# Inverting the softmax sums on GpSimd, as a power of minus one, instead of on VectorE

## The chip, the cores and the metric

One core of a Trainium2 chip runs the whole program. The metric is the device time of one execution in microseconds, the median over the runs shown. Five engines work side by side, each with its own queue in order: TensorE (matmuls), VectorE, ScalarE, GpSimd and SyncE (transfers). They wait for each other through semaphores.

## What is computed

The reference is one layer of a language model on 8 sequences of 1,024 tokens with 512 features: a token embedding, causal attention with 16 heads, and a layer of 32 experts of which each token uses 6, with a shared expert beside them. The change touches the attention's normalisation alone:

```python
S = jnp.where(delta < 0, -jnp.inf, S) + decay
C = jax.nn.softmax(S, axis=-1)
attn = jnp.einsum('hij,hjd->hid', C, V)
attn = attn.reshape(B, H, T, HD).transpose(0, 2, 1, 3).reshape(B, T, D)
return attn @ o_w.T + o_b
```

The kernel forms the exponentials, sums them over the keys, and divides the attended values by the sums only at the end: it inverts the sums (`sum_inv`) and multiplies the heads (`attn_t`) by the result.

## The kernel before

Three stages follow each other: embedding (to about 310 us), attention (to about 3,250 us, with the routing and the shared expert of the batch before worked in as its "tail"), and the experts. Attention goes over 8 batches of 4 head groups, 32 steps `s`; each step works on 128 partitions (4 heads of 32) and has 12 positions `m`, 0 to 11. The first four positions belong to the first half of the queries (`half` 0), the other eight to the second (`half` 1). The first batch and the last stand outside a loop over the six between; the tail belongs to steps of every batch but the first, so to 28.

The order on each engine is written out by hand, by position. In one position TensorE computes the scores (L1598), the values of the position before (L1621), the row scores of the next step (L1574), and "dense" work through a single PSUM bank, `ps_dense`: projections, the sums of the exponentials (L1630, at m = 1 for half 1 of the step before, at m = 5 for half 0), and in the tail the router, the shared expert's products and its `down` (L1673). ScalarE takes the exponentials (L1064) and copies the sums out of PSUM into `sum_inv` (L1083). VectorE takes the row maxima of the next step from PSUM (L1234), adds the narrowest groups of exponentials (m = 3 and 11, L1225, `add_narrow`), and in the tail normalises, routes and gates: the choice of experts (L1306 to L1324), the gate's products and clamp (L1402 to L1406, the second at m = 10), and `find_places` (from L1335), which frees `ps_dense` for `down`. GpSimd adds the wide groups of exponentials (L979, `add_probs`, at m = 1, 2 and 5 to 10), issues 12 scatters a step in the tail (L990), and multiplies the heads by the inverted sums (L986, `multiply_heads`): half 1 of the step before at m = 5, half 0 at m = 10.

The inversion is VectorE's `reciprocal` at L1249 (`invert_sums`), in four pieces of 128 columns for each half: half 1 at m = 1, 1, 4, 4, half 0 at m = 6, 8, 8, 9. Each waits for ScalarE's copy (`use.free`) and counts up `sums_inverted`, on which GpSimd waits in L985.

Who waits for what follows: the scores of m (L1596) wait for the row maxima of the position before; `out_project` (L1637) waits for the multiplied heads of all four groups; VectorE's narrow addition waits for GpSimd's addition in front of it (`added`); ScalarE's copy of the next sums waits for the multiplication that last read the tile (L1081).

Of the kernel before, what the change touches and what calls it, by code (L numbers as in the profile page):

```python
# [25 lines left out]
ALU = mybir.AluOpType  # L26
# [4 lines left out]
P = 128  # L31
# [5 lines left out]
G = H * HD // P  # L37
# [4 lines left out]
HALF = T // 2  # L42
# [18 lines left out]
def wait_apart(eng, sem, value, passed):  # L61

    wait_from_1(eng, sem, value)
    eng.sem_inc(passed, 1)  # L64
# [456 lines left out]
FINAL = G * NB  # L521
# [23 lines left out]
SOFT_PLUS_AT = {True: 6, False: 6}  # L545
ROOT_AT = {True: 7, False: 8}
LATE_SUMS_AT, LATE_MAXIMA_AT, EARLY_SUMS_AT, EARLY_MAXIMA_AT = (1, A), (2, A), (5, A), (5, B)
PIECES = 4
LATE_INVERT, EARLY_INVERT = (1, 1, 4, 4), (6, 8, 8, 9)
LATE_MULTIPLY, EARLY_MULTIPLY = 5, 10  # L550
PRODUCT_AT = {True: (7, 10), False: (9, 11)}
N_PROLOGUE = 2 * N_PROJ + 1
# [93 lines left out]
def attend(nc, io, dram, common):  # L646
    with ExitStack() as ctx:
        def sb(name, shape, dt=F32):
            return ctx.enter_context(nc.sbuf_tensor("a_" + name, shape, dt))
# [14 lines left out]
        ident, ident_b = sb("ident", [P, P]), sb("ident_b", [P, P], BF16)  # L664
        ones_b = sb("ones_b", [P, P], BF16)
        ones = sb("ones", [P, HD])
        before_b, mask_b = sb("before_b", [P, P], BF16), sb("mask_b", [P, P], BF16)
        experts_row = sb("experts_row", [P, E])
        token = sb("token", [P, 2])
# [9 lines left out]
        sum_inv = [sb(f"sum_inv{half}", [P, HALF]) for half in range(2)]  # L679
# [13 lines left out]
        size, plus, soft_w, soft_ln, soft, score = (  # L693
            sb(n, [P, 2, E]) for n in ("size", "plus", "soft_w", "soft_ln", "soft", "score"))
        soft_e, ranked, chosen = size, soft, soft_ln
        top, top_f = sb("top", [P, 2, 8]), sb("top_f", [P, 2, 8])
        is_top = sb("is_top", [P, 2, TOPK, E], BF16)
        at_top = gate_up[0][:, 0:2 * TOPK * E].rearrange("p (j k e) -> p j k e", j=2, k=TOPK)
        place, over = sb("place", [P, 2, TOPK]), sb("over", [P, 2, TOPK])
# [96 lines left out]
        passed = sem("passed")  # L796
# [23 lines left out]
        def late(kind, arg, q=None):  # L820

            n = next(n for n, (k, a, u) in enumerate(LATE) if (k, a) == (kind, arg) and (q is None or u == q))
            k = n % LATE_BANKS
            return Use(ps_ring[k], late_full[k], late_free[k], n // LATE_BANKS)

        def dense(n):
            return Use(ps_dense, dense_full, dense_free, n)
# [125 lines left out]
        @block.gpsimd  # L953
        def _(pool):
            slot_rows = dram["slots"].rearrange("e c x -> (e c) x")
            pool.sem_inc(placed, 1)
            nc.gpsimd.memset(ones_b[:], 1.0)
            nc.gpsimd.memset(ones[:], 1.0)
            nc.gpsimd.memset(rows[1][:], 0.0)
            nc.gpsimd.memset(place_i[1][:], E * CAP)  # L960
            nc.gpsimd.memset(row_max[:], NEG)
            nc.gpsimd.memset(counts_b[:], 0.0).then_inc(consts_made, 1)
            pool.wait_ge(spare_in, 16)
            pool.wait_ge(consts_made, N_MADE)
            nc.gpsimd.tensor_copy(rows[1][0:SLOT_T, :, D], spare).then_inc(slots_made, 1)
            pool.wait_ge(slots_made, 1)

            def add_probs(st, m):

                half, j, i0, width = shape(m)  # L970
                if m not in WIDE:
                    return
                if j == 1:
                    pool.wait_ge(attended, N_GROUPS * st.s + m)
                at = slice(HALF - width, HALF)
                pool.wait_ge(exp_done, ITEMS * st.s + HG * (m + 1))
                wait_from_1(pool, added, len(WIDE) * st.s + WIDE.index(m))
                total_of = first_probs[half][:, :, at]
                nc.gpsimd.tensor_tensor(total_of, total_of, probs_of(m)[:, :, 0:width], ALU.add).then_inc(added, 1)  # L979

            def multiply_heads(s, g, half):

                heads = attn_t[:, g, half_cols(half)]
                pool.wait_ge(heads_taken, 2 * s + half + 1)
                pool.wait_ge(sums_inverted, PIECES * (2 * s + half + 1))  # L985
                nc.gpsimd.tensor_tensor(heads, heads, sum_inv[half][:], ALU.mult).then_inc(heads_done, 1)  # L986

            def scatter_one(place_i, rows, k):
                j, choice = k // TOPK, k % TOPK
                nc.gpsimd.indirect_dma_start(  # L990
                    slot_rows, bass.IndirectOffsetOnAxis(ap=place_i[:, j, choice:choice + 1], axis=0), rows[:, j, :],
                    None, bounds_check=E * CAP - 1, oob_is_err=False).then_inc(scattered, 16)

            def scatter_through(count):
                pool.wait_ge(scattered, FREE + SCATTERS * count)

            def step(st):
                for m in range(N_GROUPS):
                    if m == LATE_MULTIPLY and not st.first:
                        multiply_heads(st.s - 1, (st.g - 1) % G, 1)  # L1000
                    if m == EARLY_MULTIPLY:
                        multiply_heads(st.s, st.g, 0)
                    add_probs(st, m)
                    if st.t is None:
                        continue
                    x = QUARTERS * st.t + st.g
                    if m == 0:
                        scatter_through(x)
                        pool.wait_ge(slots_out, 16 * (E + 1))
                        pool.sem_inc(rows_free, 1)  # L1010
                    if m == 1:
                        wait_apart(pool, placed, x + 1, passed)
                    for k in range(2 * TOPK):
                        if m == 1 + k * (N_GROUPS - 1) // (2 * TOPK):
                            scatter_one(place_i[(st.g + 1) % 2], rows[(st.g + 1) % 2], k)

            scatter_one(place_i[1], rows[1], 0)
            for_batches(pool, step)
            scatter_through(LATE_X)
            pool.sem_inc(rows_free, 1)  # L1020
            multiply_heads(FINAL - 1, G - 1, 1)
            wait_apart(pool, placed, LATE_X + 1, passed)
            for k in range(2 * TOPK):
                scatter_one(place_i[1], rows[1], k)
            for q in range(QUARTERS):
                wait_apart(pool, placed, LATE_X + q + 2, passed)
                for k in range(2 * TOPK):
                    scatter_one(late_place_i[q], late_rows[q], k)
# [177 lines left out]
        def _(dve):  # L1206
# [35 lines left out]
                cols = max_cols[:, tiles, :].rearrange("p i (h d) -> p i h d", d=HD)[:, :, :, 0]  # L1242
                nc.vector.tensor_tensor(cols, row_max[:, tiles, :, 0], row_max[:, tiles, :, 1], ALU.max).then_inc(max_done, 1)

            def invert_sums(half, piece, use):

                cols = slice(piece * HALF // PIECES, (piece + 1) * HALF // PIECES)
                dve.wait_ge(use.free, use.n + 1)
                nc.vector.reciprocal(sum_inv[half][:, cols], sum_inv[half][:, cols]).then_inc(sums_inverted, 1)  # L1249

            def add_residual(t, i, use):
                dve.wait_ge(residual_in[i % 2], 16 * (NT // 2 * t + i // 2 + 1))
                dve.wait_ge(use.full, use.n + 1)
# [192 lines left out]
            def step(st):  # L1446
                norm = chain = None
                if st.t is not None:
                    x = QUARTERS * st.t + st.g
                    norm, chain = Chain(dve, norm_step, x * NORM_STEPS), Chain(dve, tail_step, x * TAIL_STEPS)  # L1450
                for m in range(N_GROUPS):
                    if m == 0:
                        maxima(st.s, 1)
                    if m == HALF_GROUPS and st.rows:
                        maxima(st.s + 1, 0)
                    take_dense(st, m, A, chain)
                    take_dense(st, m, B, chain)
                    if st.t is not None:
                        tail_events(st, m, 0, norm, chain)
                    if st.rows:  # L1460
                        row_maxima(st.s + 1, m)
                    if m in NARROW:
                        add_narrow(st, m)
                    for piece in range(PIECES):
                        if m == LATE_INVERT[piece] and not st.first:
                            invert_sums(1, piece, dense(st.number("sums", 1)))
                        if m == EARLY_INVERT[piece]:
                            invert_sums(0, piece, dense(st.number("sums", 0)))
                    if st.t is not None:
                        tail_events(st, m, 1, norm, chain)  # L1470
                    take_dense(st, m, C, chain)
                if st.t is not None:
                    assert (norm.n, chain.n) == (NORM_STEPS, TAIL_STEPS), (norm.n, chain.n)
# [23 lines left out]
            chain = Chain(dve, late_step, 0)  # L1497
            add_late(1, late("out", 1))
            add_late(0, late("out", 0))
            invert_sums(1, 0, late("sums", 1))  # L1500
            invert_sums(1, 1, late("sums", 1))
            late_stats(1, chain)
            invert_sums(1, 2, late("sums", 1))
            add_late(2, late("out", 2))
            invert_sums(1, 3, late("sums", 1))
            late_stats(0, chain)
            add_late(3, late("out", 3))
            late_stats(3, chain)
# [552 lines left out]
```

## Time and profile before

| | us |
|---|---|
| time, median of 2 runs | 3521.68 (3517.07 to 3526.29) |
| span of the profiled execution | 3573.7 |
| TensorE busy | 3211.0 (90%) |
| VectorE busy | 2111.2 (59%) |
| GpSimd busy | 1669.2 (47%) |
| ScalarE busy | 1218.6 (34%) |
| reciprocals of the sums (L1249), 256 | 229.7 |
| GpSimd's wait for them ahead of L986 | 483.5 |

The busy times come from one execution under the profiler, which is 1.5% longer than the median of the runs. PE is TensorE, DVE VectorE, ACT ScalarE, POOL GpSimd. A busy share says how full a queue is and not which engine sets the time; that is read from who waits for whom.

### The profile page before, as it was taken

Reading aid. Unit: us, or ns where it says so; the run is one execution under the profiler, and the core shown is the slowest. Engines: PE = TensorE matmul, PEld = TensorE weight load, DVE = VectorE, ACT = ScalarE, POOL = GpSimd, SP = SyncE. Lnnn points to the kernel's source line nnn. Section 1 sums busy time; section 2 is a strip of 40 time slices with the busy share of each in tenths; the row PEclk is TensorE's granted clock in tenths of the full one; section 3 lists DMA queues with packets and bytes.
Section 4 is the critical chain, followed back from the end, with each engine's and each line's share of the span. In section 5 each row is a group of like instructions: output and inputs, shape, how many; then the busy total and the mean of one; then the engine's idle time right before and its main releaser. Section 6 shows DMA issues by size and latency. Waiting matters only on the chain. (4 is left out here: it accounts for less than half of the span.)

```text
span 3573.7 us, 61644 instructions
## 1 busy us (share of the span) xinstructions
PE 3211.0 (90%) x20366; PEld 1661.6 (46%) x20366; DVE 2111.2 (59%) x5862; ACT 1218.6 (34%) x2823; POOL 1669.2 (47%) x924
## 2 busy tenths in 40 slices
PE   4567999999999999999999999999999998787997
PEld 2333434444444444444444444444444444355775
DVE  6853344466646664666466646664666467655655
ACT  3661333333333332333233323333333233311111
POOL 5740345355435553555355535553555356543332
PEclk8878999999999999999999999999999998878999
DMA  5872300112121101010101010101010100206996
GB/s 178 307 267 63 108 31 1 45 48 79 52 75 34 37 14 57 16 37 13 55 19 37 13 55 19 37 13 55 19 37 13 54 19 13 77 1 184 258 256 146
DMA packets 123825, 253.64 MB, mean 71 GB/s; under 512 B 38844, under 2 KB 41532, under 8 KB 121072
## 3 DMA queue, kind: packets, MB, share of 16 engines
q1 hardware_dynamic: 79168, 200.36, 16.8%
q0 software_dynamic: 44048, 49.26, 5.4%
q8 instruction: 169, 2.77, 0.3%
q14 instruction: 152, 1.25, 0.1%
q10 hardware_dynamic: 288, 0.00, 0.0%
HBM read 144.61 MB, written 202.16 MB: 97 GB/s over the span
## 5 line engine op out<-in xcount | busy, mean ns | idle before, releaser
L979 POOL TENSOR_TENSOR a_first_probs<-a_first_probs,a_probs 128x2048 f32<-128x2048 f32 (+2 forms) x256 | 950.3, 3712 | 936.8 <-ACT a_probs L1064 845.1
L1234 DVE CUSTOM_DVE_ANT_0 a_unused<-a_ps_ring,a_work 128x512 bf16<-128x512 f32 (+3 forms) x1536 | 779.1, 555 | 818.1 <-PE a_ps_ring L1574 814.0
L1064 ACT ACTIVATE a_probs<-a_ps_ring 128x512 f32<-128x512 f32 (+3 forms) x1280 | 508.4, 473 | 373.5 <-PE a_ps_ring L1608 266.8
L1598 PE MATMUL a_ps_ring<-a_k_t,a_q_t 32*128 32x512 f32 (+3 forms) x3072 | 434.1, 535 | 87.3 <-DVE a_row_max L1234 64.3
L1574 PE MATMUL a_ps_ring<-a_q_t,a_k_t 32*128 32x512 f32 (+3 forms) x3072 | 389.1, 545 | 14.5 <-DVE a_row_max L1234 12.5
L990 POOL DMA_INDIRECT d_slots<-a_rows,a_place_i x349 | 347.1, 994 | 78.8 <-issue 70.7
L986 POOL TENSOR_TENSOR a_attn_t<-a_attn_t,a_sum_inv 128x512 f32<-128x512 f32 x64 | 81.9, 1280 | 483.6 <-DVE a_sum_inv L1249 483.5
L1598 PEld LDWEIGHTS a_ps_ring<-a_k_t,a_q_t 32*128 32x128 f32 x3072 | 153.8, 184 | 288.2 <-issue 128.3
L1574 PEld LDWEIGHTS a_ps_ring<-a_q_t,a_k_t 32*128 32x128 f32 x3072 | 144.0, 188 | 281.8 <-issue 255.4
L1621 PE MATMUL a_ps_heads<-a_probs,a_values 128*32 128x512 f32 (+3 forms) x2560 | 265.6, 488 | 0.0
L1562 PE MATMUL a_ps_dense<-a_work,a_q_w 128*128 128x512 f32 x512 | 242.0, 616 | 16.4 <-PEq L142 7.5
L1558 PEld LDWEIGHTS a_ps_dense<-a_v_w,a_work 128*128 128x128 f32 x2048 | 234.4, 192 | 37.1 <-issue 36.2
L1562 PE MATMUL a_ps_dense<-a_work,a_k_w 128*128 128x512 f32 x512 | 237.8, 607 | 12.0 <-ACT a_rows_t L1099 9.1
L1558 PE MATMUL a_ps_dense<-a_v_w,a_work 128*128 128x128 f32 x2048 | 246.5, 279 | 1.6 <-ACT a_k_t L1044 0.9
L1064 ACT ACTIVATE a_first_probs<-a_ps_ring 128x512 f32<-128x512 f32 x256 | 135.8, 606 | 322.5 <-PE a_ps_ring L1608 299.5
L1249 DVE RECIPROCAL a_sum_inv<-a_sum_inv 128x128 f32<-128x128 f32 x256 | 229.7, 928 | 1.8 <-ACT a_sum_inv L1083 1.8
L1641 PE MATMUL a_ps_dense<-a_o_w,a_attn_t 128*128 128x512 f32 x448 | 209.7, 611 | 5.2 <-issue 4.0
L1973 POOL DMA_INDIRECT out<-x_y,x_index x64 | 90.5, 1414 | 232.4 <-DMA out<-x_y,x_index 115.7
L1673 PE MATMUL a_ps_dense<-a_sd,a_inner_t 128*128 128x512 f32 x224 | 151.6, 813 | 47.5 <-DVE a_gate_up L1335 42.4
L1602 PE MATMUL a_ps_ring<-a_row_shift,a_key_shift 5*128 5x512 bf16 (+3 forms) x1536 | 166.1, 328 | 0.0
L1562 PEld LDWEIGHTS a_ps_dense<-a_work,a_q_w 128*128 128x128 f32 x512 | 94.1, 194 | 145.4 <-issue 116.4
L1562 PEld LDWEIGHTS a_ps_dense<-a_work,a_k_w 128*128 128x128 f32 x512 | 92.4, 190 | 135.3 <-issue 116.5
(284 smaller groups left out, 4364.4 us busy)
## 6 DMA issues: line engine op xcount, KB each, us to landing
d_hidden<-e_hidden SPq DMA_DIRECT2D x7, 2048.0 KB, 8.2
d_normed_t<-e_normed_t SPq DMA_DIRECT2D x7, 2048.0 KB, 12.2
a_work<-d_normed_t SPq DMA_DIRECT2D x7, 2048.0 KB
a_hidden<-d_hidden SPq DMA_DIRECT2D x56, 256.0 KB, 2.8
out<-a_hidden SPq DMA_DIRECT2D x56, 256.0 KB
d_slots<-a_rows SPq DMA_DIRECT2D x32, 408.8 KB, 5.9
x_rows<-d_slots SPq DMA_DIRECT2D x32, 408.8 KB
x_w_gate<-w_gate SPq DMA_DIRECT2D x16, 512.0 KB
```

Source lines behind the costliest of these rows:

```text
L979: nc.gpsimd.tensor_tensor(total_of, total_of, probs_of(m)[:, :, 0:width], ALU.add).then_inc(added, 1)
L990: nc.gpsimd.indirect_dma_start(slot_rows, bass.IndirectOffsetOnAxis(ap=place_i[:, j, choice:choice + 1], axis=0), rows[:, j, :], None, bou ...
L1064: nc.scalar.activation(probs_of(m)[:, h, 0:width], score_bank(m, h)[:, 0:width], ACT.Exp).then_inc(exp_done, 1)
L1234: nc.vector.tensor_tensor_reduce(unused[:, (HG * k + h) % N_UNUSED, 0:width], row_bank(k, h)[:, 0:width], decay[:, at:at + width], 1.0, NE ...
L1249: nc.vector.reciprocal(sum_inv[half][:, cols], sum_inv[half][:, cols]).then_inc(sums_inverted, 1)
L1558: mm = nc.tensor.matmul(use.bank[:, t * P:(t + 1) * P], normed_t[:, c, tile * P:(tile + 1) * P], w[:, c, g * P:(g + 1) * P], start=(c == 0 ...
L1562: mm = nc.tensor.matmul(use.bank[:], w[:, c, g * P:(g + 1) * P], normed_t[:, c, half_cols(half)], start=(c == 0), stop=(c == DC - 1))
L1574: nc.tensor.matmul(row_bank(k, h)[:, 0:width], k_t[g][dims, i * P:(i + 1) * P], q_t[g][dims, j0:j0 + width], start=True, stop=True).then_i ...
L1598: nc.tensor.matmul(score_bank(m, h)[:, 0:width], q_t[st.g][dims, j * P:(j + 1) * P], k_t[st.g][dims, i0:i0 + width], start=True, stop=False)
L1602: mm = nc.tensor.matmul(score_bank(m, h)[:, 0:width], key_shift[dims, j * P:(j + 1) * P], row_shift[st.g % 2][dims, i0:i0 + width], start= ...
L1621: mm = nc.tensor.matmul(ps_heads[dims, at], values[g][:, j, dims], probs_of(m)[:, h, 0:width], start=(j == 0), stop=(j == last_j))
L1641: mm = nc.tensor.matmul(use.bank[:], attn_t[:, g, i * P:(i + 1) * P], o_w[:, g, :], start=(g == 0), stop=(g == G - 1))
```

## The change

VectorE's reciprocals go. GpSimd raises the sums to the power minus one, one operation for the 512 columns of a half, in place, directly ahead of its multiplication, and waits for its own power in between. Positions 5 and 10 stay. The exponent is a tile of one column, filled once by a memset and read by broadcast; an unused tile is made smaller to make room.

```diff
-PIECES = 4
-LATE_INVERT, EARLY_INVERT = (1, 1, 4, 4), (6, 8, 8, 9)
 LATE_MULTIPLY, EARLY_MULTIPLY = 5, 10
...
+        minus_one = sb("minus_one", [P, 1])
...
-        top, top_f = sb("top", [P, 2, 8]), sb("top_f", [P, 2, 8])
+        top, top_f = sb("top", [P, 2, 8]), sb("top_f", [P, 2, 1])
...
+            nc.gpsimd.memset(minus_one[:], -1.0)
...
-            def multiply_heads(s, g, half):
+            def multiply_heads(s, g, half, use):

                 heads = attn_t[:, g, half_cols(half)]
                 pool.wait_ge(heads_taken, 2 * s + half + 1)
-                pool.wait_ge(sums_inverted, PIECES * (2 * s + half + 1))
+                wait_apart(pool, use.free, use.n + 1, passed)
+                nc.gpsimd.tensor_tensor(sum_inv[half][:], sum_inv[half][:], minus_one[:].broadcast_to((P, HALF)), ALU.pow).then_inc(sums_inverted, 1)
+                pool.wait_ge(sums_inverted, 2 * s + half + 1)
                 nc.gpsimd.tensor_tensor(heads, heads, sum_inv[half][:], ALU.mult).then_inc(heads_done, 1)
...
-            def invert_sums(half, piece, use):
-
-                cols = slice(piece * HALF // PIECES, (piece + 1) * HALF // PIECES)
-                dve.wait_ge(use.free, use.n + 1)
-                nc.vector.reciprocal(sum_inv[half][:, cols], sum_inv[half][:, cols]).then_inc(sums_inverted, 1)
-
...
-                    for piece in range(PIECES):
-                        if m == LATE_INVERT[piece] and not st.first:
-                            invert_sums(1, piece, dense(st.number("sums", 1)))
-                        if m == EARLY_INVERT[piece]:
-                            invert_sums(0, piece, dense(st.number("sums", 0)))
```

The calls of `multiply_heads` hand over the use of the bank that held the sums, and the four `invert_sums` behind the loop go too.

## Rows read from the trace of the kernel before

**Rows 1.** Windows view of the attention loop: busy times, granted clock.
```profile
core 0: us, PE busy (x) PEld busy (x) DVE busy (x) ACT busy (x) POOL busy (x), PEclk, DMA share, GB/s
640.00:3112.00 2472.00, 2319.39 (x15629) 1126.53 (x15628) 1530.34 (x4444) 879.57 (x2133) 1235.40 (x616) 0.96 0.11 37
```

**Rows 2.** TensorE's waits, 640 to 3,112 us: total us, times, longest.
```profile
PE a_ps_ring L1598 <- DVE a_row_max L1234: 50.9, 45, 5.1
PE a_ps_dense L1673 <- DVE a_gate_up L1335: 42.4, 25, 2.5
```

**Rows 3.** Costliest groups: count, busy us, mean ns, idle before and who ended it.
```profile
L986 POOL TENSOR_TENSOR a_attn_t<-a_attn_t,a_sum_inv 128x512 f32<-128x512 f32 x64 | 81.9, 1280 | 483.6 <-DVE a_sum_inv L1249 483.5
...
L1249 DVE RECIPROCAL a_sum_inv<-a_sum_inv 128x128 f32<-128x128 f32 x256 | 229.7, 928 | 1.8 <-ACT a_sum_inv L1083 1.8
```

**Rows 4.** The same columns, VectorE's groups with shapes kept apart.
```profile
L1395 DVE RECIPROCAL a_inner_t<-a_inner_t 128x256 f32<-128x256 f32 x56 | 96.4, 1721 | 0.0
...
L1404 DVE TENSOR_TENSOR a_inner_t<-a_gate_up,a_inner_t 128x256 f32<-128x256 f32 x56 | 23.8, 425 | 1.9
...
L1295 DVE TENSOR_TENSOR a_soft<-a_soft,a_soft_w 128x64 f32<-128x64 f32 x28 | 6.3, 225 | 1.0
```

**Rows 5.** Two lines of the gate: shortest, median and longest ns.
```profile
L1402 DVE TENSOR_TENSOR a_inner_t<-a_gate_up,a_inner_t x56: 412/446/3449, 702.6 to 3108.9; 128x256 f32<-128x256 f32 x56
...
L1406 DVE TENSOR_SCALAR a_inner_t<-a_inner_t x56: 293/294/5089, 703.5 to 3109.9; 128x256 f32<-128x256 f32 x56
```

**Rows 6.** Timeline near 3,092 us, VectorE and GpSimd: start, duration, instruction, idle before.
```profile
3091.71 5.09 DVE L1406 TENSOR_SCALAR a_inner_t<-a_inner_t 128x256 f32<-128x256 f32 x1
...
3092.09 4.54 POOL L979 TENSOR_TENSOR a_first_probs<-a_first_probs,a_probs 128x2048 f32<-128x2048 f32 x1
```

**Rows 7.** Timeline of GpSimd at m = 10 of a step with g = 2.
```profile
1606.09 1.31 POOL L986 TENSOR_TENSOR a_attn_t<-a_attn_t,a_sum_inv 128x512 f32<-128x512 f32 x1
1607.76 2.35 POOL L979 TENSOR_TENSOR a_first_probs<-a_first_probs,a_probs 128x1024 f32<-128x1024 f32 x1 [0.36 <-ACT a_probs L1064]
```

**Rows 8.** Timeline of VectorE at m = 10 and 11 of that step.
```profile
1610.49 0.42 DVE L1402 TENSOR_TENSOR a_inner_t<-a_gate_up,a_inner_t 128x256 f32<-128x256 f32 x1
...
1613.06 0.56 DVE L1335 TENSOR_TENSOR a_gate_up<-a_is_top,a_ps_dense 128x384 f32<-128x384 bf16 x1 [1.37 <-remote]
...
1621.72 0.69 DVE L1225 TENSOR_TENSOR a_first_probs<-a_first_probs,a_probs 128x512 f32<-128x512 f32 x1
```

**Rows 9.** Timeline of TensorE at `down` of that step.
```profile
1613.75 3.78 PE L1673 MATMUL a_ps_dense<-a_sd,a_inner_t 128*128 128x512 f32 x4 [2.44 <-DVE a_gate_up L1335]
```

**Rows 10.** GpSimd's last scatter ahead of m = 5, VectorE's deadline, for g = 0 to 3.
```profile
1371.36 0.98 POOL L990 DMA_INDIRECT d_slots<-a_rows,a_place_i  x1 [0.30 <-issue]
...
1382.52 0.69 DVE L1225 TENSOR_TENSOR a_first_probs<-a_first_probs,a_probs 128x512 f32<-128x512 f32 x1
...
1480.88 0.98 POOL L990 DMA_INDIRECT d_slots<-a_rows,a_place_i  x1 [2.91 <-issue]
...
1485.78 0.69 DVE L1234 CUSTOM_DVE_ANT_0 a_unused<-a_ps_ring,a_work 128x512 bf16<-128x512 f32 x1 [3.66 <-PE a_ps_ring L1574]
...
1557.44 0.98 POOL L990 DMA_INDIRECT d_slots<-a_rows,a_place_i  x1 [0.30 <-issue]
...
1569.27 0.69 DVE L1234 CUSTOM_DVE_ANT_0 a_unused<-a_ps_ring,a_work 128x512 bf16<-128x512 f32 x1 [7.41 <-PE a_ps_ring L1574]
...
1644.81 0.98 POOL L990 DMA_INDIRECT d_slots<-a_rows,a_place_i  x1 [0.30 <-issue]
...
1652.32 0.69 DVE L1234 CUSTOM_DVE_ANT_0 a_unused<-a_ps_ring,a_work 128x512 bf16<-128x512 f32 x1 [2.51 <-PE a_ps_ring L1574]
```

**Rows 11.** First batch, m = 10 and 11: GpSimd's wide addition, VectorE's narrow one behind.
```profile
479.53 2.34 POOL L979 TENSOR_TENSOR a_first_probs<-a_first_probs,a_probs 128x1024 f32<-128x1024 f32 x1
...
486.27 0.69 DVE L1225 TENSOR_TENSOR a_first_probs<-a_first_probs,a_probs 128x512 f32<-128x512 f32 x1
```

**Rows 12.** Windows view behind TensorE's wait at `down`, columns as in rows 1.
```profile
1613.50:1618.00 4.50, 4.25 (x8) 1.70 (x12) 2.62 (x16) 0.00 (x0) 0.00 (x0) 0.50 0.00 0
```

More of the change, by code:

```diff
@@ L999, in step @@
                     if m == LATE_MULTIPLY and not st.first:
-                        multiply_heads(st.s - 1, (st.g - 1) % G, 1)
+                        multiply_heads(st.s - 1, (st.g - 1) % G, 1, dense(st.number("sums", 1)))
                     if m == EARLY_MULTIPLY:
-                        multiply_heads(st.s, st.g, 0)
+                        multiply_heads(st.s, st.g, 0, dense(st.number("sums", 0)))
                     add_probs(st, m)
@@ L1020, in _ @@
             pool.sem_inc(rows_free, 1)
-            multiply_heads(FINAL - 1, G - 1, 1)
+            multiply_heads(FINAL - 1, G - 1, 1, late("sums", 1))
             wait_apart(pool, placed, LATE_X + 1, passed)
@@ L1499, in _ @@
             add_late(0, late("out", 0))
-            invert_sums(1, 0, late("sums", 1))
-            invert_sums(1, 1, late("sums", 1))
             late_stats(1, chain)
-            invert_sums(1, 2, late("sums", 1))
             add_late(2, late("out", 2))
-            invert_sums(1, 3, late("sums", 1))
             late_stats(0, chain)
```

## The prediction

> **What bounds it.** I read the windows view first, then the waits, then the timelines of one batch, engine by engine. In the attention loop, 2,472 of the 3,574 us, TensorE is busy 94% of the time at a granted clock of 0.96 [rows 1]: whatever shortens or lengthens the time must show as TensorE waiting. The reader should see in the waits how little there is to win: in that loop TensorE waited 50.9 us for VectorE's row maxima and 42.4 us for the product at L1335 [rows 2], 93 us or 2.6% together. VectorE is late only in the last third of a step, and that is the one place where the reciprocals left out could give something back. GpSimd waits for them now and delays nobody.
>
> **What is removed and added.** VectorE loses 256 reciprocals of 928 ns, 229.7 us. GpSimd gets 64 powers of 128x512 in front of its 64 multiplications of the same shape [rows 3]. One more memset at the start costs nothing: it lies among others, long before the loop. The unused tile that shrinks changes no instruction. Of waits, the reciprocals' wait for ScalarE's eviction moves to GpSimd, and GpSimd now waits for its own power ahead of the multiplication. So everything queued behind on GpSimd comes later by one power, P, less what it waits today: the wide additions, the scatters, and through `added` VectorE's narrow addition.
>
> **The price of a power.** The trace has no power on any engine. Below, it cannot be cheaper than the multiplication of the same shape, 1.28 us [rows 3]. For the rest I scale by VectorE's rows. A reciprocal grows by (1721 - 928) / 128 = 6.2 ns a column, a product by (425 - 225) / 192 = 1.04 ns [rows 3, 4], a ratio of 6. On GpSimd a function of that kind would be 6 x 1.28 = 7.6 us. A power with an arbitrary exponent is a logarithm, a product and an exponential. With each function as dear as one reciprocal, P = 7.6 + 1.3 + 7.6 = 16.5 us (an estimate); with each as dear as two, 31.7 us, my upper end. I take 16.5: a power lies nearer to two such functions than to one product. Bounds 1.28 and 31.7.
>
> **Does a running power hold VectorE?** This decides what P costs. VectorE's clamp at L1406, 0.29 us in the median [rows 5], was issued at 3091.71 and took 5.09 us. GpSimd's addition began at 3092.09 and took 4.54; the two ended within 0.2 us of each other [rows 6]. So the clamp stood still until GpSimd's instruction had ended, and the product at L1402, 0.45 us in the median, once took 3.45 [rows 5]. The Trainium skill, "SBUF — State Buffer", section "Who interferes with whom", says that a VectorE instruction with two SBUF inputs and a GpSimd instruction that reads SBUF exclude each other for the whole instruction. The trace agrees with it for the additions, 5.09 us for an operation of 0.29; by that rule a power holds VectorE for all of P and the sum is the one below, without it that of the first rival. I take it that a power holds VectorE as an addition does; operations with an operand in PSUM (the row maxima) go on.
>
> **The early half (m = 10).** The power starts where the multiplication starts today, 1606.09 in the step shown [rows 7]. VectorE reaches the gate's products at L1402 soon after, at 1610.49 today [rows 8] and somewhat earlier without its reciprocals; they have both inputs in SBUF and stand until the power ends. TensorE's `down` waits for find_places (L1335), which stands behind them on VectorE. From L1402 to TensorE's restart at 1613.75 it is 3.26 us today [rows 8, 9], of which 1.37 us was a wait that would be over by then: 1.9 us. In between GpSimd's multiplication gets its turn, 1.3 us, and perhaps the addition behind it, 2.35 us [rows 7]. So TensorE restarts 3.2 to 5.5 us after the power, at 1609.3 + P to 1611.6 + P, against 1613.75: a loss of P - 4.5 to P - 2.1, middle P - 3.3. At 16.5 that is 13.2 us, in the 28 steps with a tail 370 us. Nothing covers it, since TensorE's queue is in order. VectorE's narrow addition, at 1621.72 today [rows 8], then comes after the wide one in any case.
>
> **The late half (m = 5).** Here GpSimd is free early. The power starts when the last scatter before it ends, 0.98 us after the starts shown [rows 10]. Caught behind it are the narrow addition (0.69 us [rows 8]) and the maxima of a few columns (0.22, as the small product [rows 4]; both together 0.91), and behind these the row maxima of m = 4, for which TensorE's scores wait. Step by step of a batch, the power may last: g = 0, until the narrow addition at 1382.52, behind which the normalising for TensorE's transposes follows, 1382.52 - 1372.34 = 10.2 us; g = 1, where the maxima alone are caught, until 1485.78 less 0.22, 3.7 us from 1481.86; g = 2, until 1569.27 less 0.91, 9.9 us from 1558.42; g = 3, until 1652.32 less 0.91, 5.6 us from 1645.79 [rows 10]. Beyond that TensorE slips one for one. At 16.5: 6.3 + 12.8 + 6.6 + 10.9 = 36.6 us a batch, in seven batches 256 us.
>
> **The first batch** has no tail. The wide addition of m = 10 ended at 481.87, its reader started at 486.27 [rows 11], so a power costs P - 4.4 = 12.1 us, four times: 48 us. Its three late halves I take at the mean of the four above, 9.2 us: 27 us.
>
> **The clock.** After a wait of 2.44 us [rows 9], TensorE ran 4.5 us at a granted clock of 0.50, the lower of its two levels (1.2 of 2.4 GHz), busy 4.25 us [rows 12]: half of that, 2.1 us, is lost. The early halves pay it today; a stall in each of the 31 late halves adds 31 x 2.1 = 65 us.
>
> **The sum.** 370 + 256 + 48 + 27 + 65 = 766 us. The reciprocals' gain is inside the first term (1613.75 is a start that they delayed). The last half, behind the loop, I leave at nothing; it could cost up to P once. The profiled execution has a span of 3573.7 us, the runs' median is 3521.7, 1.5% less; the addition stands on either: 4,340 us as a span, 3521.7 + 766 = 4,288 as a time.
>
> **Rivals.**
> Port free: a power reads its operands quickly and VectorE is not held while it computes. Then only GpSimd's queue is late. The wide addition of m = 10 ended at 1610.11 and its reader comes at 1621.72 [rows 7, 8], 11.6 us to spare: 4.9 us in 28 steps, 137, and 48 in the first batch; late halves end in time. 3,707 us. Against it: what the clamp did [rows 5, 6].
> A quick power, 1.3 to 5.3 us: the early half loses at most 2.0 us a step, 56 us, the late halves 11. From 3,522 to 3,589 us, no difference to speak of. For it only the lower bound.
> The other side: the power is over before VectorE reaches the gate, so under about 3 us, and the wide addition behind doesn't catch the gate either. Then the waits for VectorE go, 93 us [rows 2], and with them the half clock, 28 x 2.1 = 59: at most 3,370 us. Against it: at P = 1.3 the addition of 2.35 us still runs when the gate comes.
> A dear power, above 31.7 us: beyond that each microsecond costs 28 + 28 + 7 = 63 us, so 45 us would give 6,090.
>
> **Chances and range.** Forecast (VectorE held, power between 5.3 and 31.7 us) 0.58; port free 0.10; quick power 0.12; faster 0.06; dear power 0.14. For the forecast's own range: at 6 us, 28 x 2.7 + 7 x 2.7 + 4 x 1.6 and some 10 for the clock, 110 us, 3,630; at 31.7, 28 x 28.4 + 7 x 97.4 + 4 x 27.3 + 3 x 24.4 + 65 = 1,724 us, 5,246. The range given takes in the quick power and leaves out the other side and the dear power, 0.20: 3,515 to 5,250. Two per cent is about what a measurement of this kernel can tell from no change; by that, slower 0.82 (forecast, port free, dear power), same 0.12, faster 0.06.
>
> **What would show it.** The mean time of the power on GpSimd is P: right between 13 and 20 us, else the sum follows by 63 us for each. VectorE's products at L1402 should have a mean of many microseconds where the median is 0.45 now, and the narrow addition at L1225, 0.69 now, likewise in late halves. TensorE should wait for VectorE twice a step, at L1673 and at L1598, in all some 700 us, with granted clock below 0.9 in the loop. Wrong would be: L1402 at its old time while GpSimd computes (the port is free), or a power of a few microseconds.

## The result, and the profile after

The changed kernel took 7,942.82 us (median of two runs, 7,940.92 to 7,944.72) against 3,521.68 before: a ratio of 2.252, interval 2.245 to 2.258. The forecast was 4,288 us, its range 3,515 to 5,250. The direction was right, the size far off: 4,421 us were lost where 766 had been worked out, 69.1 us for each of 64 powers.

The page of the changed kernel: its span, the busy times, and two rows of the span in 40 slices.

```profile
span 7939.1 us, 61453 instructions
...
PE 3381.0 (43%) x20366; PEld 1740.0 (22%) x20366; DVE 1988.4 (25%) x5606; ACT 1215.5 (15%) x2823; POOL 6913.0 (87%) x989
...
PE   5733344334533443344434433444344434432289
...
POOL 6299998999899998999899999999989999999832
```

GpSimd's busy time rose from 1,669 to 6,913 us. Its row stands at 8 and 9 through the attention stage while TensorE's stands at 3 and 4. The bound has changed engines.

The costliest groups of the page, columns as in [rows 3]:

```profile
L986 POOL TENSOR_TENSOR a_sum_inv<-a_sum_inv,a_minus_one 128x512 f32<-128x512 f32 x64 | 5245.6, 81963 | 2.6 <-ACT a_attn_t L1079 1.8
L979 POOL TENSOR_TENSOR a_first_probs<-a_first_probs,a_probs 128x2048 f32<-128x2048 f32 (+2 forms) x256 | 947.8, 3702 | 546.5 <-ACT a_probs L1066 423.2
```

One power takes 82.0 us, 64 times the multiplication of [rows 3] and five times my estimate. The 64 powers, 5,245.6 us, account for the growth of GpSimd's busy time.

The windows view of the attention loop, columns as in [rows 1], and TensorE's waits over the whole span, columns as in [rows 2]:

```profile
640.00:7400.00 6760.00, 2630.71 (x16672) 1267.13 (x16672) 1491.09 (x4442) 931.29 (x2258) 6254.15 (x695) 0.68 0.04 14
```

```profile
PE a_ps_ring L1561 <- ACT a_probs L1066: 1426.1, 23, 65.9
PE a_ps_dense L1549 <- DVE a_hidden L1406: 931.1, 13, 74.6
PE a_ps_ring L1585 <- DVE a_row_max L1236: 776.4, 81, 74.8
PE a_ps_dense L1628 <- POOL a_attn_t L988: 453.6, 8, 74.8
PE a_ps_dense L1628 <- DVE a_hidden L1406: 430.9, 6, 72.3
```

These five sum to 4,018 us; in the kernel before, the two largest waits of the loop made 93 [rows 2]. The longest single waits in these rows are 66 to 75 us: one power, less some slack. In the trace each of the 64 powers stops TensorE once, for 54 to 78 us, 66 in the mean. In the loop TensorE is busy 39% of the time, at a granted clock of 0.68 (0.96 in [rows 1]); over the span it is busy 170 us longer than before, with the same matmuls. That is the share of the loss that can lie in the clock.

How a power reaches TensorE is read from the timeline of one early half (start, duration, instruction, idle before and its releaser), GpSimd, VectorE and TensorE in order of time:

```profile
3974.50 81.96 POOL L986 TENSOR_TENSOR a_sum_inv<-a_sum_inv,a_minus_one 128x512 f32<-128x512 f32 x1
...
3981.93 0.42 DVE L1398 TENSOR_TENSOR a_inner_t<-a_gate_up,a_inner_t 128x256 f32<-128x256 f32 x1
3982.38 0.43 DVE L1400 TENSOR_TENSOR a_inner_t<-a_gate_up,a_inner_t 128x256 f32<-128x256 f32 x1
3982.84 0.29 DVE L1402 TENSOR_SCALAR a_inner_t<-a_inner_t 128x256 f32<-128x256 f32 x1
...
4056.54 1.26 POOL L988 TENSOR_TENSOR a_attn_t<-a_attn_t,a_sum_inv 128x512 f32<-128x512 f32 x1
4057.76 2.33 POOL L979 TENSOR_TENSOR a_first_probs<-a_first_probs,a_probs 128x1024 f32<-128x1024 f32 x1
...
4060.59 0.69 DVE L1227 TENSOR_TENSOR a_first_probs<-a_first_probs,a_probs 128x512 f32<-128x512 f32 x1 [69.41 <-POOL a_first_probs L979]
4061.20 0.68 DVE L1406 TENSOR_TENSOR a_hidden<-a_ps_dense,a_hidden 128x512 f32<-128x512 f32 x1
...
4061.94 5.54 PE L1549 MATMUL a_ps_dense<-a_work,a_q_w 128*128 128x512 f32 x8 [69.58 <-DVE a_hidden L1406]
```

Two things are to be seen. The gate's products and clamp (L1402 to L1406 before, L1398 to L1402 here) run at 0.42, 0.43 and 0.29 us while the power runs, 7 to 9 us after its start: VectorE is not held. It is so in all 28 steps with a tail: the 28 first products that lie inside a power took 0.42 us each. (Over all 56 the mean of this line is 2.19 us, since 21 others ran beside wide additions and took 3.9 to 5.3 us. The mean alone would have looked like the forecast's sign.)

And the stall comes through the queues: VectorE's narrow addition waits 69.4 us for GpSimd's wide one (L979), which stands behind the power; the next addition to `hidden`, which frees `ps_dense`, stands behind the narrow addition; TensorE's projection waits for that.

In a late half, here the one before, the power delays the multiplied heads:

```profile
3852.11 81.96 POOL L986 TENSOR_TENSOR a_sum_inv<-a_sum_inv,a_minus_one 128x512 f32<-128x512 f32 x1
3934.16 1.25 POOL L988 TENSOR_TENSOR a_attn_t<-a_attn_t,a_sum_inv 128x512 f32<-128x512 f32 x1
...
3935.46 5.63 PE L1628 MATMUL a_ps_dense<-a_o_w,a_attn_t 128*128 128x512 f32 x8 [54.13 <-POOL a_attn_t L988]
```

More often it delays the wide addition for which ScalarE's next exponentials wait, and TensorE behind these. The waits of the other engines, over the whole span:

```profile
DVE a_first_probs L1227 <- POOL a_first_probs L979: 1813.9, 26, 79.5
ACT a_probs L1066 <- POOL a_first_probs L979: 1610.9, 28, 75.1
```

### The profile page after: what moved, and what is told of

Same layout as the page of the kernel before. It is cut to its first block and busy times, and to the rows that moved or that the text cites. A ratio compares the mean times of both kernels' runs of the same rounds, so it can differ in the third digit from the quotient of the medians.

```text
span 7939.1 us, 61453 instructions
## 1 busy us (share of the span) xinstructions
PE 3381.0 (43%) x20366; PEld 1740.0 (22%) x20366; DVE 1988.4 (25%) x5606; ACT 1215.5 (15%) x2823; POOL 6913.0 (87%) x989
## 5 line engine op out<-in xcount | busy, mean ns | idle before, releaser
L986 POOL TENSOR_TENSOR a_sum_inv<-a_sum_inv,a_minus_one 128x512 f32<-128x512 f32 x64 | 5245.6, 81963 | 2.6 <-ACT a_attn_t L1079 1.8
L979 POOL TENSOR_TENSOR a_first_probs<-a_first_probs,a_probs 128x2048 f32<-128x2048 f32 (+2 forms) x256 | 947.8, 3702 | 546.5 <-ACT a_probs L1066 423.2
L1561 PE MATMUL a_ps_ring<-a_q_t,a_k_t 32*128 32x512 f32 (+3 forms) x3072 | 435.7, 568 | 1440.5 <-ACT a_probs L1066 1426.1
L1585 PE MATMUL a_ps_ring<-a_k_t,a_q_t 32*128 32x512 f32 (+3 forms) x3072 | 451.4, 542 | 876.7 <-DVE a_row_max L1236 776.4
L1549 PE MATMUL a_ps_dense<-a_work,a_q_w 128*128 128x512 f32 x512 | 269.8, 675 | 940.3 <-DVE a_hidden L1406 931.1
L1227 DVE TENSOR_TENSOR a_first_probs<-a_first_probs,a_probs 128x512 f32<-128x512 f32 x64 | 46.3, 723 | 2339.5 <-POOL a_first_probs L979 1813.9
L1628 PE MATMUL a_ps_dense<-a_o_w,a_attn_t 128*128 128x512 f32 x448 | 238.8, 682 | 885.2 <-POOL a_attn_t L988 453.6
L1549 PEld LDWEIGHTS a_ps_dense<-a_work,a_q_w 128*128 128x128 f32 x512 | 104.9, 216 | 1084.9 <-DVE a_hidden L1406 934.5
L1628 PEld LDWEIGHTS a_ps_dense<-a_o_w,a_attn_t 128*128 128x128 f32 x448 | 92.7, 218 | 1005.4 <-issue 516.2
L1545 PE MATMUL a_ps_dense<-a_v_w,a_work 128*128 128x128 f32 x2048 | 292.2, 310 | 1.6 <-ACT a_k_t L1046 0.9
L1545 PEld LDWEIGHTS a_ps_dense<-a_v_w,a_work 128*128 128x128 f32 x2048 | 280.1, 223 | 54.4 <-issue 53.6
L1549 PE MATMUL a_ps_dense<-a_work,a_k_w 128*128 128x512 f32 x512 | 237.6, 607 | 10.8 <-ACT a_rows_t L1101 9.1
L1046 ACT ACTIVATE a_q_t<-a_ps_dense,a_q_b 128x512 f32<-128x512 f32 x64 | 44.0, 688 | 1206.8 <-PE a_ps_dense L1549 1206.8
```

What stands on the lines that cost most here:

```text
L986: nc.gpsimd.tensor_tensor(sum_inv[half][:], sum_inv[half][:], minus_one[:].broadcast_to((P, HALF)), ALU.pow).then_inc(sums_inverted, 1)
L1545: mm = nc.tensor.matmul(use.bank[:, t * P:(t + 1) * P], normed_t[:, c, tile * P:(tile + 1) * P], w[:, c, g * P:(g + 1) * P], start=(c == 0 ...
L1549: mm = nc.tensor.matmul(use.bank[:], w[:, c, g * P:(g + 1) * P], normed_t[:, c, half_cols(half)], start=(c == 0), stop=(c == DC - 1))
L1561: nc.tensor.matmul(row_bank(k, h)[:, 0:width], k_t[g][dims, i * P:(i + 1) * P], q_t[g][dims, j0:j0 + width], start=True, stop=True).then_i ...
L1585: nc.tensor.matmul(score_bank(m, h)[:, 0:width], q_t[st.g][dims, j * P:(j + 1) * P], k_t[st.g][dims, i0:i0 + width], start=True, stop=False)
L1628: mm = nc.tensor.matmul(use.bank[:], attn_t[:, g, i * P:(i + 1) * P], o_w[:, g, :], start=(g == 0), stop=(g == G - 1))
```

## The experiments

The theory after the result: a power costs 82 us, doesn't hold VectorE, and stops TensorE only through GpSimd's queue, by its length less the slack that each half has (the queue theory, the port-free rival's mechanism). The runs bear it out for the long power; for the short ones they add two things, the clock and additions that arrive at another place. Its rival is the one forecast: VectorE stands while GpSimd's instruction runs. Each run has the kernel before beside it on the same chip, at 3,524 to 3,528 us; losses are differences to that.

**No inversion at all.** What do the reciprocals' removal and the multiplication alone bring?

```diff
-                nc.gpsimd.tensor_tensor(sum_inv[half][:], ..., ALU.pow).then_inc(sums_inverted, 1)
-                pool.wait_ge(sums_inverted, 2 * s + half + 1)
```

> The power is taken out of the changed kernel and nothing is put in its place: the sums are not inverted at all, and the heads are multiplied by them as they are. What is left is the gain of leaving out VectorE's 256 reciprocals, at a price of nothing. By the waits of before, VectorE delayed TensorE by 93 us in the loop, and a lower clock behind those waits cost up to 59 us more; if VectorE's lateness there came from the reciprocals, the time falls to between 3,370 and 3,450 us. If it came from the queue as a whole and from GpSimd's additions holding the gate, it stays within 1% of 3,522 us.

3,503.49 us, ratio 0.993 (0.991 to 0.996). All that any other place of the inversion could gain is 24 us. TensorE's waits here, from 640 to 3,050 us, answer to [rows 2]:

```profile
PE a_ps_ring L1583 <- DVE a_row_max L1234: 41.6, 51, 3.6
PE a_ps_dense L1658 <- DVE a_gate_up L1329: 27.9, 27, 1.1
```

The waits of 50.9 and 42.4 us shrink and don't go. The rival of the other side, which let both go, was too generous at 3,370.

**A power of about the length I had assumed**, over 103 of the 512 columns:

```diff
-                nc.gpsimd.tensor_tensor(sum_inv[half][:], sum_inv[half][:], minus_one[:].broadcast_to((P, HALF)), ALU.pow)
+                nc.gpsimd.tensor_tensor(sum_inv[half][:, 0:103], sum_inv[half][:, 0:103], minus_one[:].broadcast_to((P, 103)), ALU.pow)
```

> The power covers 103 of the 512 columns, the other sums are left as they are. If a power costs 82 us for 512 columns and by the column (0.160 us), it lasts 16.5 us, the price that the prediction assumed. Port theory (a power holds VectorE as an addition does): 4,288 us, the prediction's sum. Queue theory (VectorE goes on, only what stands behind the power on GpSimd is late): 3,707 us, the sum of the port-free rival, less what the reciprocals give back, 3,560 to 3,710 us.

3,925.48 us, ratio 1.114 (1.111 to 1.117), a loss of 398. The power's line in this kernel (shortest, median, longest ns, first and last start):

```profile
L986 POOL TENSOR_TENSOR a_sum_inv<-a_sum_inv,a_minus_one x64: 16789/16827/16843, 406.2 to 3473.1; 128x103 f32<-128x103 f32 x64
```

16.8 us for 103 columns is 0.163 us a column; 512 make 83.6 against 82.0 measured. The gate's first product stays at 0.42 us in the median and its longest is 3.9 us, no more than an addition explains. So even at my own price the forecast's sum is not met, and the port-free rival's 3,707 is not either. The power itself leaves VectorE alone, as that rival says, but 218 us more are lost than it reckons. On the page TensorE is busy 3,303.5 us, against 3,189.8 without an inversion, at a granted clock of 0.91 against 0.96: 114 us for which the rival had no term. The runs by halves, below, show more.

**Multiplications in place of the power**: 13 of 128x512, each waiting for the one before, by a column of ones.

```diff
-            nc.gpsimd.memset(minus_one[:], -1.0)
+            nc.gpsimd.memset(minus_one[:], 1.0)
...
-                nc.gpsimd.tensor_tensor(sum_inv[half][:], sum_inv[half][:], minus_one[:].broadcast_to((P, HALF)), ALU.pow)
-                pool.wait_ge(sums_inverted, 2 * s + half + 1)
+                for r in range(13):
+                    nc.gpsimd.tensor_tensor(sum_inv[half][:], ..., ALU.mult).then_inc(sums_inverted, 1)
+                    pool.wait_ge(sums_inverted, 13 * (2 * s + half) + r + 1)
```

> In the place of the power stand thirteen multiplications of the same 128x512 tile by the same broadcast column, now holding one, each waiting for the one before: 13 x 1.27 = 16.5 us and some gaps, so the length of the 103-column power, but with operands moving all the time. The sums are not inverted. If what spares VectorE is the broadcast operand, VectorE's products in the gate keep 0.42 us and the time is that of the 103-column power. If what spares it is that a power moves its operands rarely, the multiplications hold VectorE's products by up to 1.3 us each, and the time is 100 to 300 us above that of the 103-column power.

3,875.30 us, ratio 1.100 (1.097 to 1.103). The time is not above that of the 103 columns, as the expectation for holding had it, but the 13 last 14.8 us and not 16.5. One multiplication takes 1.04 us, so the broadcast operand is not what makes a power dear. And VectorE is held. The 13 on GpSimd and the gate's lines in this kernel, then the lines of the next one, whose power is a microsecond shorter:

```profile
1776.40 14.81 POOL L987 TENSOR_TENSOR a_sum_inv<-a_sum_inv,a_minus_one 128x512 f32<-128x512 f32 x13
...
L1399 DVE TENSOR_TENSOR a_inner_t<-a_gate_up,a_inner_t x56: 424/813/4299, 737.4 to 3394.2; 128x256 f32<-128x256 f32 x56
...
L1403 DVE TENSOR_SCALAR a_inner_t<-a_inner_t x56: 293/1011/5090, 738.3 to 3398.6; 128x256 f32<-128x256 f32 x56
```

```profile
L986 POOL TENSOR_TENSOR a_sum_inv<-a_sum_inv,a_minus_one x64: 13732/13775/13786, 403.9 to 3338.2; 128x84 f32<-128x84 f32 x64
...
L1398 DVE TENSOR_TENSOR a_inner_t<-a_gate_up,a_inner_t x56: 419/424/3880, 727.9 to 3311.7; 128x256 f32<-128x256 f32 x56
...
L1402 DVE TENSOR_SCALAR a_inner_t<-a_inner_t x56: 293/294/5154, 728.8 to 3316.1; 128x256 f32<-128x256 f32 x56
```

**A power of that length**, over 84 columns (the edit as for 103):

> One power over 84 of the 512 columns (the other sums stay un-inverted, so the output is not the reference's). At 0.1634 us a column it should last 13.7 us, exactly as long as the 13 chained multiplications that gave 3,875 us, while those held VectorE and a power, so far, did not. If only the lateness of GpSimd's queue counts, the time is the same, 3,860 to 3,890 us. If the holding of VectorE was part of the multiplications' price, the power is cheaper: from the 103 columns, 3,925 us less 3.1 us x 64 = 198, about 3,730 us (3,690 to 3,790). VectorE's gate product at 0.42 us in the median and its longest one at no more than an addition's 5.1 us.

3,789.86 us, ratio 1.076 (1.074 to 1.078), 85 us less than the multiplications: the upper edge of what holding's share foretold. But the two are not equally long, as the expectation took them to be: the 13 last 14.7 us from the first start to the last end in the mean (14.4 to 14.8), 0.95 us more than the power. At 44 us for each further microsecond (the table below) some 42 of the 85 us go with that, and some 43 are left for holding (an estimate). What tells the mechanism apart is the operations themselves. The medians of all 56 mix in those that ran elsewhere; the 27 first products beside the multiplications took 0.70 to 0.90 us, the second ones 1.14, the clamps 1.01. Beside a power of 13.8 us they took 0.42, 0.42 and 0.29. The lateness behind the power is the larger part, a loss of 265 us.

**The two halves apart**, with the full power. In one half the power, in the other VectorE's reciprocals as before:

```diff
-                pool.wait_ge(sums_inverted, PIECES * (2 * s + half + 1))
+                if half == 1:
+                    wait_apart(pool, use.free, use.n + 1, passed)
+                    nc.gpsimd.tensor_tensor(sum_inv[half][:], ..., ALU.pow).then_inc(sums_powered, 1)
+                    pool.wait_ge(sums_powered, s + 1)
+                else:
+                    pool.wait_ge(sums_inverted, PIECES * (s + 1))
```

This is the late half; for the early one the test reads `half == 0`.

> Power on GpSimd in the late halves alone (m = 5, 32 of 64); the early halves keep VectorE's four reciprocals. Queue theory: GpSimd starts the power some 16 us before its next addition is due, and ScalarE needs that addition only two positions later, 6 us more, so of 82 us some 60 to 66 show in each of 32: 5,440 to 5,630 us. Port theory would have VectorE's narrow addition at m = 3 last tens of us.

> The power in the early halves alone; the late halves keep VectorE's reciprocals. The late halves alone gave 5,594.9 us, a loss of 2,067 of the 4,421 us of the full change. If the halves don't overlap in their slack, the early ones bring the rest, 2,354 us: 5,880 us, or 73.6 us for each of 32 powers of 82, a slack of 8.4. With the 11.6 us of slack that the port-free rival gave the early half it is 70.4 x 32 = 2,250: 5,780 us. Below 5,700 the two halves would share one slack, and the full change would lose it only once.

5,594.91 us (late) and 5,862.36 (early), one run each: losses of 2,067 and 2,337 us, together 4,404 of the 4,421. The early half came nearer to a slack of 8.4 than to the 11.6 of the port-free rival. The halves add up; they share no slack. TensorE's largest waits, late halves alone and then early halves alone:

```profile
PE a_ps_ring L1584 <- ACT a_probs L1072: 1424.7, 23, 66.0
PE a_ps_dense L1651 <- POOL a_attn_t L994: 378.9, 7, 54.2
```

```profile
PE a_ps_dense L1572 <- DVE a_hidden L1420: 933.1, 13, 74.6
PE a_ps_ring L1608 <- DVE a_row_max L1242: 765.2, 73, 74.7
PE a_ps_dense L1651 <- DVE a_hidden L1420: 428.6, 6, 72.0
```

They are the five waits of the full change, sorted by cause: the late power stops TensorE through ScalarE's exponentials and the heads, the early one through VectorE's queue behind the narrow addition. A late power loses 2,067 / 32 = 64.6 us, a slack of 17.4; an early one 73.0, a slack of 9.0. These slacks are net of the clock: TensorE's stops themselves, 32 in each trace, are 61.0 and 71.6 us in the mean, and TensorE is busy 137 and 82 us longer than without an inversion (3,326.6 and 3,271.4 us against 3,189.8).

**The same with 103 columns**, to split the loss at my own price:

> The power over 103 columns, 16.8 us, in the early halves alone (the other sums of these halves stay un-inverted, so the output is not the reference's); the late halves keep VectorE's reciprocals. Three accounts of the loss of an early half: my prediction's (VectorE held) 16.8 - 3.3 = 13.5 us in 28 steps and 12.4 in four, 428 us; the port-free rival's, slack 11.6, 5.2 x 28 + 12.4 x 4 = 195 us; the slack of 9.0 us that the full power showed in these halves, 7.8 x 32 = 250 us. Beside 3,526 us that is 3,954, 3,721 and 3,776 us.

> The same power of 16.8 us in the late halves alone (the other sums of these halves stay un-inverted, so the output is not the reference's); the early halves keep the reciprocals. My prediction's account (VectorE held) gave 6.6 + 13.1 + 6.9 + 11.2 = 37.8 us a batch, some 290 us with the first and 65 for the clock: 3,880 us. The port-free rival and the mean slack of 17.4 us that the full power showed in these halves give no loss: 3,500 to 3,540 us. What the early and late runs don't explain of the 398 us of both is then the halves' slack being shared; if the late halves lose some 150 us, to about 3,675, their slack differs from step to step and the port-free rival's 'in time' was the error.

3,789.51 us (ratio 1.075, 1.073 to 1.077) and 3,649.75 (1.036, 1.033 to 1.038): 265 and 126 us, together 391 of 398. The early slack of 9.0 us holds at both lengths (251 expected by it). The late halves lose 3.9 us each although their mean slack exceeds the power. The trace of that run shows why, behind a power that ended at 770.23 (VectorE, GpSimd and TensorE in order of time):

```profile
776.65 5.31 DVE L1305 TENSOR_TENSOR a_soft<-a_soft,a_soft_w 128x64 f32<-128x64 f32 x1
777.33 4.54 POOL L982 TENSOR_TENSOR a_first_probs<-a_first_probs,a_probs 128x2048 f32<-128x2048 f32 x1
...
782.41 5.24 DVE L1311 SCALAR_TENSOR_TENSOR a_soft<-a_soft,a_plus 128x64 f32<-128x64 f32 x1
783.04 4.51 POOL L982 TENSOR_TENSOR a_first_probs<-a_first_probs,a_probs 128x2048 f32<-128x2048 f32 x1
...
788.92 1.22 PE L1608 MATMUL a_ps_ring<-a_k_t,a_q_t 32*128 32x512 f32 x2 [4.79 <-DVE a_row_max L1242]
```

The power doesn't hold VectorE, but it moves GpSimd's wide additions to where VectorE has two small operations of 0.22 us (the first is L1295 in [rows 4]). These stand until the additions end, the row maxima come late behind them, and TensorE's scores wait. Of 28 each, 14 and 12 are held so in this run, and TensorE stops 12 times for 4.8 to 5.6 us, 58 us in all. Its busy time is 62 us longer than without an inversion (3,251.5 us). The two together are about what the late halves lose.

**Where the slack ends**, 64 and 32 columns:

> One power over 64 of the 512 columns (the other sums stay un-inverted, so the output is not the reference's): 10.5 us. It asks where GpSimd's slack ends. The margin of 11.6 us that the port-free rival named would make it free: as without any inversion, 3,490 to 3,520 us. The loss at 103 columns (436 us above no inversion, or 6.8 us for each of 64 halves) puts the mean slack at 10 us: then some halves lose and others don't, 3,510 to 3,600 us. If the loss is a straight line through the origin (436 x 10.5 / 16.8 = 272), there is no slack: about 3,775 us.

> One power over 32 of the 512 columns (the other sums stay un-inverted, so the output is not the reference's): 5.3 us. The losses above no inversion at 10.6, 13.8 and 16.8 us were 87, 286 and 422 us, which puts the end of GpSimd's slack between 9 and 10 us. By that a power of 5.3 us costs nothing: 3,490 to 3,520 us. If a few halves have less slack than the mean, 3,520 to 3,550 us. A wait of VectorE's of the kind that my prediction named (stands until the power ends) would show as a longest narrow addition of 5 us and more; by the runs so far it stays under 0.8.

3,590.76 us (ratio 1.020, 1.017 to 1.022) and 3,551.96 (1.007, 1.006 to 1.009). In all, with TensorE's busy time and the rest of the span, which is its idle time, from the page of one execution each:

| columns | one power, us | loss, us | TensorE busy, us | TensorE idle, us |
|---|---|---|---|---|
| none | 0 | -24 | 3,189.8 | 313.4 |
| 32 | 5.47 | 26 | 3,219.0 | 329.4 |
| 64 | 10.57 | 66 | 3,232.7 | 356.1 |
| 84 | 13.77 | 265 | 3,299.9 | 481.0 |
| 103 | 16.83 | 398 | 3,303.5 | 619.2 |
| 512 | 81.96 | 4,421 | 3,381.0 | 4,558.1 |

From the row of 32 columns on, each further microsecond of a power costs 8, 62, 44 and 62 us. That the steps are so uneven lies in the busy time, the same matmuls at a lower granted clock: it grows by 67 us from 64 to 84 columns and by 4 from 84 to 103. The idle time alone grows by 5, 39, 45 and 60 us for each microsecond: more and more of the 64 powers are exposed, in the end nearly all.

Even 5.5 us gives back more than the 24 of the reciprocals; that expectation, nothing lost, missed, and the 3,520 to 3,550 for a few halves with less slack was met but for 2 us. Of the 48 us between no inversion and 32 columns the pages show 29 as TensorE's busy time and 16 as its idle time. VectorE is held in new places here too: an operation of the tail (L1345) that takes 0.25 us at most without an inversion lasts up to 2.28 us. Whether that is what TensorE waits for was not followed further. VectorE's narrow addition never lasted over 0.80 us in that run.

**Does the price go by elements?** The power over all columns of 32 partitions, a quarter of them:

```diff
+                nc.gpsimd.tensor_tensor(sum_inv[half][0:32, :], sum_inv[half][0:32, :], minus_one[0:32, :].broadcast_to((32, HALF)), ALU.pow)
```

> The power over all 512 columns but 32 of the 128 partitions (the other sums stay un-inverted, so the output is not the reference's). If the price goes by columns, as 0.163 us each for 64, 84, 103 and 512 of them suggests, it is 82 us as over 128 partitions, and the time 7,900 to 7,960 us. If it goes by elements, it is 20.5 us, and the time, from the 103 columns with 62 us for each further microsecond, about 3,925 + 3.7 x 62 = 4,150 us.

7,949.81 us, one run, and the power's line reads:

```profile
L986 POOL TENSOR_TENSOR a_sum_inv<-a_sum_inv,a_minus_one x64: 81917/81965/82267, 406.7 to 7435.3; 32x512 f32<-32x512 f32 x64
```

It goes by columns: a quarter of the elements costs the same.

**ScalarE as the inverter**, in search of a version that beats both: its copy out of PSUM takes the logarithm, a second operation in place the exponential of minus that.

```diff
-                nc.scalar.activation(sum_inv[half][:], use.bank[:], ACT.Identity).then_inc(use.free, 1)
+                nc.scalar.activation(sum_inv[half][:], use.bank[:], ACT.Ln).then_inc(use.free, 1)
+                act.wait_ge(use.free, use.n + 1)
+                nc.scalar.activation(sum_inv[half][:], sum_inv[half][:], ACT.Exp, scale=-1.0).then_inc(sums_inverted, 1)
```

> Neither GpSimd nor VectorE inverts: ScalarE's eviction of the sums takes their logarithm, and a second ScalarE operation in place, the exponential of minus that, gives the inverse; GpSimd only multiplies. Leaving the inversion out altogether gave 3,503.5 us, a ratio of 0.993 to before. If ScalarE's additional operation (a 128x512 one, 64 times, about half a microsecond each as its evictions) hides, as ScalarE is busy for a third of the time, the time is that of no inversion: 3,490 to 3,515 us, a ratio of 0.990 to 0.997. If it delays the exponentials for which TensorE's next matmuls wait, it gives this back: 3,520 to 3,570 us.

3,520.32 us, ratio 0.999 (0.997 to 1.000): not told apart from before. The additional operation takes 0.63 us (40.3 us for 64, in the groups), and of the 24 us some 17 are given back (3,520.3 less 3,503.5). No complete version here is faster than the kernel before by more than its measurement tells.

## Why the prediction was wrong

**The price of a power failed.** "I take 16.5", with an upper bound of 31.7, scaled VectorE's ratio of reciprocal to product onto GpSimd's multiplication. It is 82.0 us, beyond the bound. No row of before had a function on GpSimd, and the ratio of one engine's two operations said nothing about another's. With 82.0 in the forecast's own formulas, the sum is 28 x 78.7 + 7 x 298.6 + 4 x 77.6 + 3 x 74.6 + 65 = 4,893 us, a time of 8,415. So the price alone moves the forecast by 4,127 us, more than the whole miss of 3,655. The dear-power rival, given 0.14, is the case that came.

**"I take it that a power holds VectorE as an addition does" failed too.** The clamp of [rows 5, 6] was held by an addition; a multiplication holds as well. A power doesn't. (The clamp has one SBUF input; the product at L1402, once 3.45 us, has two, and is the better example for the sentence that the prediction cites.) The Trainium skill, "SBUF — State Buffer", section "Who interferes with whom", has VectorE instructions with two SBUF inputs and GpSimd instructions that read SBUF exclude each other; the runs agree for additions (5.31 us instead of 0.22 at L1305) and multiplications (0.70 to 0.90 us instead of 0.42), and differ for the power, under which the gate's products ran at 0.42 us. The measurement decides. This error pointed the other way: with the right price the forecast's formulas, whose deadlines follow from holding, come out 472 us above the 7,943 measured. That is not what holding would have cost, as the clock's term in them is wrong too (below).

**The early half's place was right, its path wrong.** TensorE does stop for VectorE behind m = 10, in the half shown at a projection (L1549) and not at `down`. But VectorE waits for a semaphore, at the narrow addition, and not inside the gate. P - 3.3 was P - 9.0. "VectorE's narrow addition ... then comes after the wide one in any case" named the very wait and took no loss from it.

**The late half**: the deadlines of [rows 10] were VectorE's, 3.7 to 10.2 us. At 82 us they didn't bind. What binds is ScalarE's next exponentials and the heads, at 17.4 us of slack in the mean. At 16.8 us it is row maxima after all, as forecast, but at a later position and behind operations that displaced additions hold, not the power: 126 us lost, where the forecast had 283 and the clock. The last half, which the forecast left at nothing, stopped TensorE like the others, for 69 us.

**The port-free rival** was right that a power leaves VectorE alone. At 16.8 us it had 195 us for an early half's slack of 11.6, against 265 measured; its "late halves end in time" cost another 126. That is its miss of about 200 us at this price, and it has two causes: TensorE's busy time grew by 75 and 62 us in these two runs (3,264.9 and 3,251.5 us against 3,189.8), and "only GpSimd's queue is late" left out what the displaced additions then hold.

**The removal** was rightly held to be small, below 93 us [rows 2]; it is 24.

**The clock**: granted clock well below 0.9 in the loop, as forecast, but at five times the price; at 16.8 us it was 0.92 from 640 to 3,400 us. Its term was too small: against no inversion TensorE's busy time grew by 191 us, and at 16.8 us by 114, where 65 was reckoned.

## What to carry to other kernels

An operation that the trace has never shown on its engine can cost 64 times what its neighbour there does: a power on GpSimd is no cheap relative of a multiplication, and a bound taken from another engine's ratio is no bound. When an operation enters an in-order queue, ask first who waits for each thing behind it, and read the slack from those waits; below the slack it costs little, far above it nearly every microsecond counts once per instance. Then ask what the operations behind it will meet at their new place: here additions that came 17 us late held VectorE where they had not before. A half-idle engine (47% busy here) says nothing about that slack, which was 9 us in one half and 17 in the other.

## What the runs showed of the hardware

GpSimd's power over float operands takes about 0.16 us a column: 5.47, 10.57, 13.77, 16.83 and 81.96 us for 32, 64, 84, 103 and 512 columns, and 81.97 us for 512 columns of 32 partitions. The Trainium skill, "GPSIMD Engine Reference", section "Performance versus the Vector engine", describes GpSimd as eight cores of 16 lanes; if each core goes through the columns of its own partitions, fewer partitions leave cores idle and save no time, and the 32 partitions show that nothing is saved.

VectorE works undisturbed beside a power, with operands in SBUF, while an addition or a multiplication on GpSimd holds it. In the kernel with 64 columns 176 of VectorE's additions and products with both inputs in SBUF lie inside a power, from 0.2 to 10.2 us after its start, and none took 0.1 us longer than the shortest of its kind. One exception stands in the changed kernel: a narrow addition that began 0.2 us into a power took 1.46 us instead of 0.69. Why a power doesn't hold VectorE was not settled: no run here shows when it reads its operands.
